# Reordered attention steps, shared routing tables and row tiles in turn in a two-layer attention and expert kernel

### What is the reference?

```python
def rmsnorm(x, scale):
    return x / jnp.sqrt(jnp.mean(x * x, axis=-1, keepdims=True)) * scale
def attention(x, ...):                      # q, k: rope, then elu + 1; g: sigmoid
    def step(carry, inp):                   # chunks of 64 tokens
        S = S + jnp.einsum('bhtd,bhte->bhde', kc, vc)
        Z = Z + kc.sum(axis=2)
        num = jnp.einsum('bhtd,bhde->bhte', qc, S)
        den = jnp.einsum('bhtd,bhd->bht', qc, Z)[..., None] + 1e-06
        return ((S, Z), gc * (num / den))
    return out @ Wo + bo
def moe(x, ...):                            # top 2 of softmax, capacity 1280 an expert
    h = jax.nn.gelu(xf[tok] @ W1[eid] + b1[eid], approximate=False) @ W2[eid] + b2[eid]
    out = out.at[tok].add(gate[:, None] * h)

x = x + attention(rmsnorm(x, norm1_scale), ...)
x = _layernorm(x_in + x + moe(rmsnorm(x, norm2_scale), ...))
# second layer: layernorm, top 2 of 8 by logits, capacity 1280
gu = jnp.einsum('ecd,efd->ecf', xb, w12); g, u = jnp.split(gu, 2, axis=-1)
yb = jnp.einsum('ecf,edf->ecd', jax.nn.silu(g) * u, w3)
return _layernorm(x + scatter_add(gate * yb))
```

### Which lines change?

In the attention step GpSimd adds the bias to the residual before rb and after phi of the next tile; VectorE's product ra comes before the second mask; the router's weights are extended at the start of step 0; 8 warm matmuls are issued instead of 16, the table of exponentials is loaded at the start. In the routings GpSimd makes every third column table, VectorE two thirds of them and 18 row tables spread over the order, ScalarE 46. The fold of the second router's weights with scale and bias moves from the between phase into the first routing, on ScalarE. In the last unit of each expert phase the second product is made one row tile after the other, each scaled and added on its own. In the final phase ScalarE and GpSimd normalize every second tile each, and both groups loaded early go through before the rest.

```diff
-WARM = 16
+WARM = 8
@@ attention, GpSimd
                     nc.gpsimd.tensor_tensor(by_head(og[:, n % 2, :]), ...).then_inc(s_og, 1)
+                if (n := at(-1)) is not None:
+                    after(pool, s_x1, n - 1)
+                    pool.wait_ge(s_phi, min(n + 2, NT))
+                    nc.gpsimd.tensor_tensor(xb[:, n % 2, 0:D], X[:, n, :], bo[:, :], ALU.add).then_inc(s_xb, 1)
...
                 if (n := at(1)) is not None:
                     pool.wait_ge(s_qk, n + 1)
...
-                if (n := at(-1)) is not None:
-                    after(pool, s_x1, n - 1)
-                    nc.gpsimd.tensor_tensor(xb[:, n % 2, 0:D], X[:, n, :], bo[:, :], ALU.add).then_inc(s_xb, 1)
@@ attention, VectorE
-                if (n := at(0)) is not None:
-                    mask(n, 1)
                 if (n := at(1)) is not None:
                     dve.wait_ge(s_qk, n + 1)
                     V.tensor_tensor(ra..., qk..., cs, ALU.mult).then_inc(s_ra, 1)
...
+                if (n := at(0)) is not None:
+                    mask(n, 1)
+                if (n := at(1)) is not None:
                     dve.wait_ge(s_rb, 2 * n + 2)
@@ attention, TensorE: extend_weights() of t == 0 goes ahead of the transposes of phi
@@ routing
-DVE_PAIRS = 14
-ACT_PAIRS = 2 * NT - DVE_PAIRS
+PAIRS = [(n, n // 2, n % 2) for n in range(2 * NT)]
+POOL_COLS = [n for n in range(2 * NT) if n % 3 == 2]
+DVE_COLS = [n for n in range(2 * NT) if n % 3 != 2]
+DVE_ROWS = [n for n in range(2 * NT) if n % 7 in (3, 6)]
+ACT_ROWS = [n for n in range(2 * NT) if n % 7 not in (3, 6)]
-        self.sel = sb("sel", [P, E, NT], BF16)
+        self.sel = sb("sel", [P, NT, E], BF16)
+    def columns(self, pool):
+        pool.wait_ge(self.s_set, 3)
+        pool.wait_ge(self.s_pc, 2)
+        for n, T, c in PAIRS:
+            if n in POOL_COLS:
+                nc.gpsimd.tensor_scalar(self.col[:, n, :], self.iota[:, 0:SC], self.pcf[:, 1, c, T:T + 1], self.token(n, T),
+                                        ALU.is_equal, ALU.mult).then_inc(self.s_colp, 1)
@@ expert phase, last unit
+                if u == UNITS - 1:
+                    add_rows(u, each=True)          # waits s_yb for each row tile
...
+                if more:
+                    for f in range(NF):
+                        for j in range(UT):
+                            ins = second(f, j)
+                    ins.then_inc(s_y, 1)
+                else:
                     for j in range(UT):
+                        for f in range(NF):
+                            ins = second(f, j)
+                        ins.then_inc(s_y, 1)
...
-                keep_busy(nc, bank[7], ws[0], 26)
+                keep_busy(nc, bank[7], ws[0], 20)
@@ between phase, TensorE (the fold's matmuls move to the first routing)
-            keep_busy(nc, bank[7], ws0, 4)
@@ final phase
-                for r in range(G):
+                for r in range(0, G, 2):
                     nc.scalar.activation(xo[:, g * G + r, :], X[:, g * G + r, :], ACT.Identity, ...)
+        @block.gpsimd
+        def _(pool):
+            for g in range(GROUPS):
+                pool.wait_ge(s_nb, g + 1)
+                for r in range(1, G, 2):
+                    nc.gpsimd.tensor_scalar(xo[:, g * G + r, :], X[:, g * G + r, :], rs..., nb..., ALU.mult, ALU.add)
+            for g in range(HEAD):
+                moments(g)
+            for g in range(HEAD):
+                scales(g)
+            for g in range(HEAD, GROUPS):
+                moments(g, g - 1 if g > HEAD else None)
```

More of the change, by code:

```diff
@@ L291, in step @@
                                             ALU.mult).then_inc(s_og, 1)
+                if (n := at(-1)) is not None:
+                    after(pool, s_x1, n - 1)
+                    pool.wait_ge(s_phi, min(n + 2, NT))
+                    nc.gpsimd.tensor_tensor(xb[:, n % 2, 0:D], X[:, n, :], bo[:, :], ALU.add).then_inc(s_xb, 1)
+                    if n == 0:
+                        pool.wait_ge(s_wxe, 1)
+                    pool.wait_ge(s_lx, n + 1)
+                    nc.gpsimd.tensor_tensor(xb[:, n % 2, D:DX], lx[:, n % 2, :], bor[:, :], ALU.add).then_inc(s_xbx, 1)
                 if (n := at(1)) is not None:
@@ L335, in turned, with squares @@
                 nc.scalar.activation(xT[:, n % 2, 0, :, :], tx_ps, ACT.Copy).then_inc(s_xT, 1)
+            def squares(n):
+                loaded(act, n)
+                after(act, s_ssq1, n - 1)
+                nc.scalar.activation(junk[:, 0, n % 2, :], X[:, n, :], ACT.Square, scale=float(D) ** -0.5,
+                                     accum_out=ssq1[:, n:n + 1]).then_inc(s_ssq1, 1)
+            act.wait_ge(s_cst, 3)
+            nc.scalar.activation(warm[:, :], less1[:, :], ACT.Exp)
             act.wait_ge(l_cols, 16)
@@ L340, in _ @@
                 high(k, half_a)
+            squares(0)
             turned(0)
@@ L368, in step @@
                     nc.scalar.activation(lx[:, n % 2, :], b_pg[:, D:DX], ACT.Copy).then_inc(s_lx, 1)
[L369 to L373, removed]
+                if t == -1:
+                    act.wait_ge(s_wt, 1)
+                    nc.scalar.activation(woT[:, :, :], b_to[:, :].rearrange("p (m d) -> p m d", m=KD), ACT.Copy).then_inc(s_wte, 1)
+                if (n := at(5)) is not None and n:
+                    squares(n)
                 if (n := at(-1)) is not None:
@@ L445, in step @@
                 if t == 0:
-                    dve.wait_ge(l_id, 16)
-                    for m in range(KD):
-                        V.tensor_scalar(bob[:, m, :], ident, 0.0, cols[:, 2 * KD + m:2 * KD + m + 1], ALU.mult, ALU.add).then_inc(s_bob, 1)
                     dve.wait_ge(l_cst, 16)
@@ L494, in step @@
                                     qk[:, :].rearrange("p (h d) -> p h d", d=HALF), cs, ALU.mult).then_inc(s_ra, 1)
+                if t == -1:
+                    dve.wait_ge(l_id, 16)
+                    for m in range(KD):
+                        V.tensor_scalar(bob[:, m, :], ident, 0.0, cols[:, 2 * KD + m:2 * KD + m + 1], ALU.mult, ALU.add).then_inc(s_bob, 1)
+                if (n := at(0)) is not None:
+                    mask(n, 1)
+                if (n := at(1)) is not None:
                     dve.wait_ge(s_rb, 2 * n + 2)
@@ L566, in step @@
                     turn(n)
+                if t == 0:
+                    extend_weights()
                 if (n := at(0)) is not None:
@@ L664, in __init__ @@
         self.s_v, self.s_ex, self.s_dl, self.s_sel, self.s_rank = map(sem, ("v", "ex", "dl", "sel", "rank"))
-        self.s_set, self.s_pc, self.s_row, self.s_rowd, self.s_col = map(sem, ("set", "pc", "row", "rowd", "col"))
+        self.s_set, self.s_pc, self.s_row, self.s_rowd, self.s_col, self.s_colp = map(sem, ("set", "pc", "row", "rowd", "col", "colp"))
         self.s_f, self.s_fs, self.s_idx, self.s_meta, self.s_ms = map(sem, ("f", "fs", "idx", "meta", "ms"))
@@ L679, in rows, with token @@
         act.wait_ge(self.s_pc, 2)
-        for n in range(ACT_PAIRS):
-            T, c = n // 2, n % 2
+        for n, T, c in PAIRS:
+            if n in DVE_ROWS:
+                continue
             nc.scalar.activation(self.row[:, n, :], self.iota, ACT.Sign, bias=self.brow[:, c, T:T + 1]).then_inc(self.s_row, 1)
+    def token(self, n, T):
+        return self.tok2[:, T:T + 1] if n in DVE_ROWS else self.cst[:, C_TOK + T:C_TOK + T + 1]
+    def columns(self, pool):
+        nc = self.nc
+        pool.wait_ge(self.s_set, 3)
+        pool.wait_ge(self.s_pc, 2)
+        for n, T, c in PAIRS:
+            if n in POOL_COLS:
+                nc.gpsimd.tensor_scalar(self.col[:, n, :], self.iota[:, 0:SC], self.pcf[:, 1, c, T:T + 1], self.token(n, T),
+                                        ALU.is_equal, ALU.mult).then_inc(self.s_colp, 1)
     def store(self, sp):
@@ L723, in select @@
                                              op0=ALU.mult, op1=ALU.add))
-        V.tensor_tensor(self.sel[:, :, :].rearrange("p e t -> p t e"), oh[:, 0, :, :], oh[:, 1, :, :], ALU.add).then_inc(self.s_sel, 1)
+        V.tensor_tensor(self.sel[:, :, :], oh[:, 0, :, :], oh[:, 1, :, :], ALU.add).then_inc(self.s_sel, 1)
         dve.wait_ge(self.s_ex, 1)
@@ L749, in select @@
         dve.wait_ge(self.s_set, 3)
[L751 to L757, removed]
+        for n, T, c in PAIRS:
+            if n in DVE_COLS:
+                V.tensor_scalar(self.col[:, n, :], self.iota[:, 0:SC], self.pcf[:, 1, c, T:T + 1], self.token(n, T), ALU.is_equal,
+                                ALU.mult).then_inc(self.s_col, 1)
+            if n in DVE_ROWS:
                 V.tensor_scalar(self.row[:, n, :], self.iota, self.pcf[:, 0, c, T:T + 1], 0.5, ALU.is_ge,
@@ L773, in place @@
         pe.wait_ge(self.s_sel, 1)
-        cols = self.sel[:, :, :].rearrange("p e t -> p (e t)")
+        cols = self.sel[:, :, :].rearrange("p t e -> p e t")
         nc.tensor.matmul(bank[1][:, 0:NT * E], self.ones[:, :], cols, start=True, stop=True).then_inc(self.s_rank, 1)
```

(98 more changed lines are left out.)

35 lines of the change are left out of this document (10 added, 25 removed).

### What did one profiled run look like?

One profiled execution on the slowest core, in us unless ns is written; L12 is line 12 of the kernel. 1 busy time (PEld: TensorE's weight loads), 2 busy tenths in 40 slices (PEclk: granted clock), 3 DMA queues, 4 the chain that ended last, 5 costly groups with the idle time before them and its releaser, 6 DMA issues. The chain is left out here.

```text
span 1586.3 us, 36285 instructions
## 1 busy us (share of the span) xinstructions
PE 1481.5 (93%) x11781; PEld 1435.1 (90%) x11781; DVE 1032.5 (65%) x2893; ACT 744.9 (47%) x1773; POOL 735.8 (46%) x735
## 2 busy tenths in 40 slices
PE   8999985799999999999967999999999999999992
PEld 7777774799999999999866999999999999999992
DVE  5998887567667667667484656565655665566454
ACT  4666654355455455455353434343343434343335
POOL 3667650466566566565322443443344434433420
PEclk9999995799999999999967999999999999999996
DMA  7121222333433443442512231323123131411126
GB/s 251 42 67 37 63 67 47 116 94 47 100 93 47 99 94 49 97 124 44 160 67 103 31 116 27 107 33 106 33 57 83 33 106 27 113 34 27 28 28 217
DMA packets 64548, 123.47 MB, mean 78 GB/s; under 512 B 14304, under 2 KB 52832, under 8 KB 61792
## 3 DMA queue, kind: packets, MB, share of 16 engines
q0 software_dynamic: 36416, 46.58, 17.9%
q1 hardware_dynamic: 28064, 76.07, 13.3%
HBM read 79.71 MB, written 42.90 MB: 77 GB/s over the span
## 5 line engine op out<-in xcount | busy, mean ns | idle before, releaser
L917 POOL DMA_INDIRECT acc<-ysb,IDX x160 | 258.6, 1616 | 133.9 <-ACT ysb L1011 65.1
L1048 DVE TENSOR_TENSOR E_hraw<-E_sg,bank 128x256 f32<-128x256 f32 x320 | 134.5, 420 | 285.9 <-ACT E_sg L984 285.9
L912 POOL DMA_INDIRECT E_mg<-meta,IDX x160 | 151.3, 946 | 338.2 <-DVE E_gate L1032 312.6
L1101 PE MATMUL bank<-E_xT,ws 128*128 128x256 f32 x960 | 272.0, 283 | 5.0 <-DVE E_xT L1023 5.0
L1102 PE MATMUL bank<-E_xT,ws 128*128 128x256 f32 x960 | 271.5, 283 | 0.0
L1103 PE MATMUL bank<-E_xT,ws 128*128 128x256 f32 x960 | 271.4, 283 | 0.0
L1059 DVE TENSOR_TENSOR E_hT<-E_hraw,E_hT 128x256 fp32r<-128x256 f32 x640 | 258.8, 414 | 0.0
L984 ACT ACTIVATE E_sg<-bank 128x256 f32<-128x256 f32 x320 | 121.5, 384 | 256.7 <-PE bank L1103 254.3
L1055 DVE CAST E_hT<-E_hraw 128x256 fp32r<-128x256 f32 x640 | 201.9, 315 | 58.8 <-ACT E_hraw L987 51.5
L1101 PEld LDWEIGHTS bank<-E_xT,ws 128*128 128x128 f32 x960 | 182.9, 191 | 5.8 <-issue 5.8
L1101 PE MATMUL bank<-ws,E_hT 128*128 128x256 f32 x640 | 183.9, 287 | 0.0
(11 more groups left out here) (206 smaller groups left out, 3998.4 us busy)
## 6 DMA issues: line engine op xcount, KB each, us to landing
wraw<-in_w_ffn SPq DMA_DIRECT2D x8, 3072.0 KB, 10.6
wraw<-in_w_moe SPq DMA_DIRECT2D x8, 2048.0 KB, 7.8
X<-acc SPq DMA_DIRECT2D x16, 512.0 KB, 5.1
acc<-x SPq DMA_DIRECT2D x32, 128.0 KB, 1.7
xn<-xn SPq DMA_DIRECT2D x32, 128.0 KB, 1.7
acc<-X POOLq DMA_DIRECT2D x4, 1024.0 KB, 8.5
acc<-X SPq DMA_DIRECT2D x8, 512.0 KB, 2.6
out<-C_xo SPq DMA_DIRECT2D x8, 512.0 KB, 3.6
```

The source lines that it names most:

```text
L912: nc.gpsimd.indirect_dma_start(out=mg[:, j, :], out_offset=None, in_=meta_dram, in_offset=at_slots(u, j)).then_inc(s_gm, 16)
L917: nc.gpsimd.indirect_dma_start(out=acc_dram, out_offset=at_slots(u, j), in_=ysb[:, j, :], in_offset=None, compute_op=ALU.add).then_inc(s_y ...
L1048: V.tensor_tensor(hraw[:, f % RING, :], sg[:, f % RING, :], bank[f % RING][:, UW:2 * UW], ALU.mult).then_inc(s_hm, 1)
L1101: nc.tensor.matmul(out, wh, mh, start=first, stop=False)
```

### How fast was the old version?

| what | value |
|---|---|
| median of three runs | 1589.09 us |
| profiled execution | 1588.1 us, span 1586.3 us |
| PE busy | 1481.5 us, 93% |
| DVE busy | 1032.5 us, 65% |
| ACT busy | 744.9 us, 47% |
| POOL busy | 735.8 us, 46% |
| attention phase | about 0 to 249 us, a step of 6.85 us |
| first routing, DVE's part | 249.42 to 281.5 us |
| between phase, to the first gather | 773 to 840 us |
| final phase | 1555.6 to 1586.3 us |

### What was predicted before the run?

The prediction took the kernel as a chain of stages with different limits, VectorE and TensorE both near the attention step's length. Savings of 5 + 2 + 8 + 4 + 2.5 + 4 = 25 us gave 1564 us, range 1552 to 1575 us.

### Faster or slower?

Change in run time: -2.3%.

The kernel takes 1552.49 us (median of four runs, 1552.01 to 1558.44) where the kernel before took 1589.77 us beside it (1588.67 to 1591.64). The ratio is 0.9773, 95% interval 0.9747 to 0.9799: 37 us faster. The profiled span falls from 1586.3 to 1550.5 us, by 35.8 us.

A forecast was written before the change was run, and what follows sets the result against it.

The forecast's parts named there:

- The attention loop: Attention steps: filling VectorE's wait with ra and moving GpSimd's add save 0.15 us a step, 5 us over 32 tiles.
- The start: Start of the kernel: extending the router's weights earlier gives about 2 us.
- The routings: Both routings: dividing the tables anew and writing the selection in order save 4 us each, 8 us.
- Row tiles in turn: End of each expert stage: first scatter add goes ahead while TensorE makes the second tile; 1.9 us, twice, 4 us.
- the fold: Stage between: without the fold and four spare matmuls it starts 2.5 us sooner.
- The final phase: Final stage: normalization shared with GpSimd leaves VectorE's moments as limit, and one group's wait goes; 4 us.

### Why the time came out lower than forecast

The forecast was 1564 us, 25 us less than before (its terms add up to 25.5 us); the kernel took 1552.49 us, 37 us less, inside the range of 1552 to 1575 us by 0.5 us. That it stayed inside owes something to luck: attention gained 12.3 us more than was counted, the routings and the final phase 3.3 us less. The main cause of the gain is the order of the attention step, whose share was taken far too small: 19.3 of the 35.8 us between the profiled spans.

**The attention loop: the step that failed.** The prediction saw both losses of VectorE, the wait before the second mask and the residual add beside rot. It counted only 0.15 us a step for them, 5 us in all, since ra would run beside rb and become slow, the second mask and the numerator would come later, and TensorE had only about 0.35 us of slack. Measured, the step fell by 0.45 us, 13.5 us over thirty steps. ra did become slow, 1.16 us for 0.84 us. But the waits before the masks fell from 17.2 to 4.4 us in the loop and rot from 0.92 to 0.69 us, and the later mask shows no cost. So the step fell to what TensorE needs: it is busy 63.66 of 64 us, where it was busy 60.26 us, and VectorE now waits for it before x1 (6.4 us in 29 steps). The forecast should have taken TensorE's slack whole, 64 us less 60.26 us, or 0.4 us a step; the remaining 0.05 us goes with TensorE's own busy time, which fell from 6.49 to 6.41 us a step. The prediction's 0.35 us of slack is near this, but it does not follow from the 5.99 busy of 6.85 us that it gives, which leave 0.86 us. In the kernel before, ra placed ahead of the second mask alone brought the end of the attention phase forward by 10.1 us, GpSimd's add placed ahead of rb alone by 9.4 us, and both by 15.3 us of the whole change's 19.3 us. With the add alone the last seven steps took 6.50 us for 6.85 us, with rot at 0.69 us for 0.89 us and ra at 0.68 us for 0.86 us; with both orders the steps behind the first took 6.48 us, as with the whole change. So both count, and TensorE caps their sum.

**Why phi is shorter, and why that is no gain.** phi fell from 1.10 to 0.73 us, and the prediction left it at its old length. But it ends no sooner. In the kernel before, the reciprocal that og needs begins at 116.39 us, and GpSimd's og begins 0.08 us ahead of phi (timeline, GpSimd and VectorE):

```profile
116.39 0.24 DVE L458 RECIPROCAL A_rden<-A_den 128x16 f32<-128x16 f32 x1
116.76 0.62 POOL L289 TENSOR_TENSOR A_og<-A_ng,A_rden 128x256 f32<-128x256 f32 x1
116.84 1.09 DVE L472 SCALAR_TENSOR_TENSOR A_phi<-A_ex,A_rot 128x512 f32<-128x512 f32 x1
```

phi ends at 117.93 us, 0.55 us after og's end at 117.38 us and 1.54 us after the reciprocal's start. After the change x1 waits 0.29 us for TensorE, and phi begins 0.51 us behind og:

```profile
42.32 0.24 DVE L463 RECIPROCAL A_rden<-A_den 128x16 f32<-128x16 f32 x1
42.69 0.62 POOL L290 TENSOR_TENSOR A_og<-A_ng,A_rden 128x256 f32<-128x256 f32 x1 [1.49 <-DVE A_ng L460]
42.85 0.43 DVE L471 TENSOR_TENSOR x<-bank,A_xb 128x264 f32<-128x264 f32 x1 [0.29 <-PE bank L625]
43.20 0.68 DVE L477 SCALAR_TENSOR_TENSOR A_phi<-A_ex,A_rot 128x512 f32<-128x512 f32 x1
```

It takes 0.68 us and ends at 43.88 us, 1.56 us after the reciprocal's start: the row is shorter because it begins later, with most of og already done. Over 29 steps of the loop this distance is 1.55 us before and 1.65 us after on the mean. In 21 of them og begins 0.32 to 0.51 us ahead of phi; in the other eight phi begins first, as at 108.70 us, where it takes 0.72 us, and og, begun at 108.83 us, takes 1.07 us and ends 0.48 us after phi. So of the two the one that begins later is held up, for most of what is left of the other. The Trainium skill, "SBUF — State Buffer", section "SBUF: two separate sides", describes the pair of ports that the two engines share as "an exclusive lock, not a bandwidth split"; these times agree with it. With GpSimd's wait for phi taken out of the new kernel, phi stayed at 0.76 us and the steps behind the first at 6.48 us: that wait is not the cause.

**The end of attention: left out of the sum.** From the last denominator of the loop to the routing the phase takes 13.0 us for 16.0 us. In the kernel before, TensorE's granted clock is 0.51 there, the 1.2 GHz level; after, 1.00, the 2.4 GHz level (length, busy times by engine, clock, DMA share, GB/s; before, then after):

```profile
236.00:246.00 10.00, 7.99 (x27) 5.17 (x26) 2.42 (x7) 3.00 (x11) 2.27 (x5) 0.51 0.12 39
```

```profile
219.00:227.00 8.00, 5.60 (x30) 3.81 (x30) 2.85 (x9) 3.39 (x12) 3.01 (x6) 1.00 0.19 66
```

The output product of a tile takes 2.13 us at the lower level and 1.16 us at the upper one. The clock goes with the moved add: the kernel before with the add moved alone kept the clock and took 13.0 us, and with the mask moved alone it had 0.54 and took 16.0 us. Why is open: before the last tile's transposes TensorE idled 1.60 us in the one and 1.59 us in the other.

**The start.** Counted 2 us, measured 2.9 us. The first denominator no longer waits 2.21 us for the extended weights; the earlier transposes and the shorter warming gave almost nothing before that, since the first scaled product waits for a load and GpSimd's r1 and comes at 14.24 us for 14.44 us. Part of the 2.9 us hangs on the clock of one execution: without GpSimd's wait for phi the first denominator of the new kernel came at 25.09 us, with TensorE's granted clock at 0.50 from 20.2 to 23.6 us, where it was 1.00 with the whole change.

**The routings: right in kind, too large.** Counted 8 us, measured 6.6 us. The prediction took 13.5 us for the tables from VectorE's and ScalarE's shares and no time for GpSimd's. GpSimd needs 0.70 us a table, 14.7 us for 21, and became the last. With the tables divided as before, the new kernel lost 2.7 us a routing, not 4 us. The selection written in order saved 0.85 us on VectorE (0.42 us for 1.27 us), but only 0.4 us to the slot numbers, since the products that read it with a step take 0.61 and 0.63 us for 0.37 and 0.42 us.

**Row tiles in turn: right; the fold: smaller than it looks.** For the row tiles 4 us was counted and 4.6 us measured: the first scatter add ends before the second row tile is scaled. For the stage between, without the fold and four spare matmuls, 2.5 us was counted and 3.3 us measured. But in the profiled execution of the kernel before, TensorE's granted clock was 0.50, the lower level, from 775.5 to 778.9 us, inside this stage. In the kernel before with nothing but the second mask moved behind ra the stage's code is the same, the clock stayed at 1.00, and it took 32.16 us for 33.75 us (the kernel before, then that one; the clock is the first number behind the engines' busy times):

```profile
772.20:805.90 33.70, 32.28 (x243) 29.53 (x241) 18.61 (x103) 18.12 (x51) 17.30 (x34) 0.95 0.56 208
```

```profile
764.50:796.60 32.10, 30.74 (x243) 28.46 (x241) 18.62 (x103) 18.12 (x51) 17.27 (x35) 1.00 0.59 218
```

TensorE idled 1.32 us ahead of the stretch in the one and 1.33 us at the same place in the other, so why the clock fell is open. About 1.6 of the 3.3 us goes with the clock and 1.7 us is left for the change. Neither the row tiles nor the fold was tested alone.

**The final phase: half.** Counted 4 us, measured 2.1 us. The last normalization ends 3.7 us sooner behind the first loaded statistics (13.25 us for 16.99 us), but then the stores are behind: the DMA engines are busy all the time. The stretch before, then after (DMA share and GB/s last):

```profile
1565.00:1586.00 21.00, 0.00 (x0) 0.00 (x0) 11.63 (x62) 14.99 (x34) 0.00 (x0) 0.50 0.91 330
```

```profile
1532.00:1550.00 18.00, 0.00 (x0) 0.00 (x0) 11.29 (x60) 7.68 (x18) 6.57 (x12) 0.50 1.02 366
```

At a share of 0.91 there was little left to give; after, 1.02 and 366 GB/s, with 5.0 us of stores behind the last normalization for 3.4 us. The prediction had no term for that limit.

### What carries over to other kernels?

Where two engines each sit near the length of a software-pipelined step, an order that frees one is worth up to the slack of the next engine: read that slack as length minus busy time, and forecast it whole when the freed time is larger. An operation that takes two lengths in the same loop, as phi, ra and rot do here, may be waiting for another engine inside its own row; look for what began just before it. Then look where the row ends: one that is shorter because it begins later has gained nothing. Compare the granted clock of a stage before its time is put down to an edit. Before halving the arithmetic of a closing stage, read the DMA share of that stage.

### What was not expected of the hardware?

og on GpSimd and phi on VectorE delay each other in both directions: og takes 0.62 us when first and 1.07 us when begun 0.13 us behind phi, phi 0.72 us when first and 1.09 us when begun 0.08 us behind og. Two drains of the same pipeline, with the same 1.6 us of idle TensorE before the last tile, were granted 1.00 and 0.54 of its clock, which is worth 3 us. A stretch of 3.4 us at the lower level (granted clock 0.50) lay in the start or in the stage between of some kernels and not of others that do the same there; it goes with 1.4 us in the one and 1.6 us in the other. The 16 DMA engines moved loads and stores together at 366 GB/s over 18 us and were busy throughout.
